# Four tile buffers instead of five, and the x and x2 groups taken one to two tile pairs later, in an eight-core graph network

## The chip, the cores and the metric

The kernel runs on the 8 cores of one Trainium2 chip. The cores do not talk to each other: each computes 512 of the 4096 output rows and reads everything it needs from memory. The metric is the device time of the slowest core, in microseconds. Before the change it is 560.33 us, the median of three runs (558.82 to 560.55).

## The reference, cut to what matters

```
# x, x2: 4096 x 128;  adj: 4096 x 4096, float32
x = x + gnn0(layernorm(x), x2, adj)   # ax = adj @ layernorm(x) and adj @ x2, then three
                                      # relu layers of 128 x 128 for each, and a merge
x = x + ffn0(layernorm(x))            # on the highest-scored half of the tokens
x = x + weights(adj) @ (layernorm(x) @ W + B)
x = x + moe(layernorm(x))             # 8 experts, the best 2 of each token
```

The change touches the first line only. There each matrix product is done as three products of rounded parts, `hi*hi + hi*lo + lo*hi`, so every operand has to be split into a high part (a rounding copy) and a low part (what the copy left over).

## The kernel before, in words

Each core computes the two products with the whole of `adj`, since the layers behind them need all rows. It takes `adj` in 128 **tile pairs** (512 KB, 128 x 1024 floats each). Pair n passes five stations, called here by their names in the code:

- SyncE (SP) issues its load into the buffer `raw[n % A1]`, A1 = 5 (L359). From pair 5 on it first waits until `lo` of pair n - 5 is done.
- ScalarE's `hi(n)` (L605) makes the high part `ahi[n % R1]`, R1 = 4. It waits for the load and, from pair 4 on, until TensorE is done with pair n - 4.
- VectorE's `lo(n)` (L890) subtracts and gives `alo[n % R1]`.
- TensorE multiplies: 12 matmuls of 512 columns (L1333 to L1335), six against x2 (branch 1) and then six against x (branch 0). These are called **unit n**.

The matrices x and x2 come in eight **groups** of four 128-row tiles. Groups 0 to 3 are loaded by themselves, 4 and 5 together and 6 and 7 together; the loads are called x load 0 to 5 (`XU`, L313) and x2 load 0 to 5 (`VM`, L317). Of x2 a group needs `x2_high` on ScalarE (L588) and `x2_low` on GpSimd (L444). Of x it needs, in a chain over three engines: the statistics on VectorE (`x_stats`, L907 and L910), the scale on GpSimd (`x_scale`, L433 to L437, the last of which, `nmr`, is the shift that ScalarE needs), the norm and the high part on ScalarE (`x1_high`: four of L596, then L599), and `x1_low` on GpSimd (L452). For group 0 VectorE does the norm itself (L1067).

The first 24 units alternate between two blocks of 512 output rows, so that they use x at half the pace: unit 4g is the first that needs group g, for g up to 5; groups 6 and 7 are first needed by units 24 and 26.

Every engine works strictly in the order in which its instructions are written, and a wait holds up all that is queued behind it. Small tables say behind which pair a group's work stands: `X_AT` and `X2_AT` for SP's loads, `X_STATS_AT` for VectorE, `X2_HIGH_AT` and `X1_HIGH_AT` for ScalarE. SP's one queue also carries, from pair 21 on, the row of small constants `rw` copied to all 128 partitions (L365, behind the load of pair 21), the weights `wp` (1.2 MB, L367 and L368, behind pair 22), and the tiles for the later sensitivity stage (`sens`, L324, behind pair 23 first), whose positions are fixed in pairs too.

Of the kernel before, what the change touches and what calls it, by code (L numbers as in the profile page):

```python
# [23 lines left out]
def build_program(nc, adj_tiles, x_in, x2_in, wpack_in, rows_in, moe_w1_in, moe_w2_in, sens_dram, parts_dram, out, cols, first_cols, rows):  # L24
# [5 lines left out]
    ALU = mybir.AluOpType  # L30
# [4 lines left out]
    D = P  # L35
# [4 lines left out]
    CT = CW // P  # L40
    U1 = 2
    NU1 = T // U1
    XG = [(0, 4), (4, 8), (8, 12), (12, 16), (16, 24), (24, 32)]
    XG_OF = [next(i for i, (a, b) in enumerate(XG) if a <= g * CT < b) for g in range(NC)]
# [1 line left out]
    HB = 4  # L46
    KEEP = N // 2 - 1
    EPS = 1e-5
    A1, R1 = 5, 4
    ALL1 = NC * NU1  # L50
    TINY = 1e-18
    SB = 3
# [35 lines left out]
    with ctx:  # L88
        def sb(name, shape, dt=f32):
            return ctx.enter_context(nc.sbuf_tensor(name, shape, dt))  # L90

        def sem(name):
            return ctx.enter_context(nc.semaphore(name))
# [13 lines left out]
        XU = sb("XU", [P, T, D])  # L107
# [4 lines left out]
        hT = sb("hT", [P, HB, CW])  # L112
# [11 lines left out]
        mv = sb("mv", [P, 2 * T, 2])  # L124
        rs_v = sb("rs_v", [P, 2 * T])
        rs_y = sb("rs_y", [P, 2 * T])
# [142 lines left out]
        x2hi_r, x2lo_r, x1n_r, x1hi_r, x1lo_r = sem("x2hi"), sem("x2lo"), sem("x1_norm"), sem("x1hi"), sem("x1lo")  # L269
        nmr1_ready, x_stat, rs1_ready = sem("nmr1_ready"), sem("x_stat"), sem("rs1_ready")  # L270
# [38 lines left out]
        def _(sp):  # L309
# [5 lines left out]
            def load_x2(i):  # L315
                a, b = XG[i]
                sp.dma_start(VM[:, a:b, :], x2_v[:, a:b, :]).then_inc(x2_in_s[i], 16)  # L317
# [26 lines left out]
            LOAD_AT, STORE_AT = sens_at((7, 11, 16)), sens_at((18, 24, 29))  # L344
            load_x(0)
            load_x2(0)
            X_AT, X2_AT = {1: 1, 4: 2, 6: 3, 9: 4, 15: 5}, {3: 1, 5: 2, 7: 3, 10: 4, 17: 5}
            for c in range(NC):
                for p in range(NU1):
                    n = c * NU1 + p  # L350
# [231 lines left out]
        def _(act):  # L582
# [5 lines left out]
                act.activation(xhi[1][:, s, :], VM[:, s, :], ACT.Copy).then_inc(x2hi_r, 1)  # L588

            def x1_high(g):  # L590
                act.wait_ge(nmr1_ready, XG_OF[g] + 1)
                if g >= 4:
                    act.wait_ge(x1lo_r, g - 3)
                for k in range(CT if g else 0):
                    t = g * CT + k
                    act.activation(hT[:, g % 4, k * D:(k + 1) * D], XU[:, t, :], ACT.Identity, bias=nmr[:, t:t + 1],  # L596
                                   scale=rs_y[:, t:t + 1]).then_inc(x1n_r, 1)
                act.wait_ge(x1n_r, CT * (g + 1))
                act.activation(xhi[0][:, g * CT:(g + 1) * CT, :], hT[:, g % 4, :], ACT.Copy).then_inc(x1hi_r, 1)  # L599
# [106 lines left out]
                    if n in WEIGHT_AT:  # L706
                        sensitivity(*WEIGHT_AT[n])

            X2_HIGH_AT, X1_HIGH_AT = {2: 1, 5: 2, 8: 3, 12: 4, 14: 5}, {3: 1, 7: 2, 10: 3, 13: 4, 15: 5}
            LATE_HIGH_AT = {21: 6, 23: 7}  # L710
            x2_high(0)
            for n in range(HALVED):
# [131 lines left out]
        def _(dve):  # L844
# [43 lines left out]
            def lo(n):  # L888
                dve.wait_ge(hi_ready, n + 1)
                dve.tensor_tensor(alo[n % R1][:, :], raw[n % A1][:, :], ahi[n % R1][:, :].bitcast(f32), ALU.subtract).then_inc(lo_ready, 1)  # L890
# [12 lines left out]
            def x_stats(i):  # L903
                a, b = XG[i]
                dve.wait_ge(x_in_s[i], 16)
                for t in range(a, b):
                    own.do(dve.bn_stats(bn6[:, t, :], XU[:, t, :]))  # L907
                own.wait()
                for t in range(a, b):
                    dve.bn_aggr(mv[:, t, :], bn6[:, t, :]).then_inc(x_stat, 1)  # L910
# [4 lines left out]
            def mask(g, s):  # L915
                if s < len(SENS[g]):
                    dve.wait_ge(sens_in[s], 16 * (g + 1))
                    dve.scalar_tensor_tensor(out=sens[s][:, :], in0=sens[s][:, :], scalar=1.0, in1=sens[s][:, :],  # L918
                                             op0=ALU.is_lt, op1=ALU.mult).then_inc(msk_ready, 1)

            def square(g, s):
                if s < len(SENS[g]):
                    dve.wait_ge(rec_done, SENS[g][s] + 1)
                    dve.scalar_tensor_tensor(out=sens[s][:, :], in0=sens[s][:, :], scalar=2.0, in1=sens[s][:, :],  # L924
                                             op0=ALU.subtract, op1=ALU.mult).then_inc(q_ready, 1)
# [10 lines left out]
            def stats_of(c):  # L936

                own.wait()
                for k in range(CT):
                    dve.bn_aggr(mv[:, k, :], bn6[:, k, :]).then_inc(stat_ready, 1)  # L940
# [7 lines left out]
            def norm_of(c):  # L948

                dve.wait_ge(stat_ready, CT * c)  # L950
                dve.wait_ge(rs_ready, c)
                norm(c)

            def state(c):
                dve.tensor_tensor(XU[:, tiles(c - 1), :], x3[:, :, :], VM[:, tiles(c - 1), :], ALU.add).then_inc(u_ready, 1)
                dve.wait_ge(u_ready, c)

            def router(c, scratch):
                own.link(dve.tensor_tensor(scratch, VM[:, tiles(c - 1), :], R("wr").unsqueeze(1).to_broadcast([P, CT, D]), ALU.mult))
                own.link(dve.tensor_reduce(out=rsum[:, :], in_=scratch, op=ALU.add, axis=AX))  # L960
                dve.tensor_tensor(wtok[:, tiles(c - 1)], rsum[:, :], R("br").to_broadcast([P, CT]), ALU.add).then_inc(w_ready, 1)
                dve.wait_ge(w_ready, c)

            def stats_before(c):
                for k in range(CT):
                    t = c * CT - CT + k
                    own.do(dve.bn_stats(bnx[:, t, :], XU[:, t, :]))
# [6 lines left out]
            def with_bias(c):  # L974

                dve.wait_ge(x1hi_r, NC)
                dve.wait_ge(x2lo_r, NC)
                own.do(dve.tensor_tensor(XU[:, tiles(c - 1), :], XU[:, tiles(c - 1), :], R("bm").unsqueeze(1).to_broadcast([P, CT, D]), ALU.add))

            def sums_low(c):  # L980
                for b in (1, 0):
                    dve.wait_ge(mhi_ready, 6 * c - 6 + 2 - b)
                    dve.tensor_tensor(mlo[b], MAIN[c - 1][b][:, :], mhi[b].bitcast(f32), ALU.subtract).then_inc(mlo_ready, 1)

            def layer_low(c, i):
                for b in (1, 0):
                    dve.wait_ge(mhi_ready, 6 * c - 6 + 2 * i + 2 - b)
                    dve.tensor_tensor(mlo[b], ms[:, b, :], mhi[b].bitcast(f32), ALU.subtract).then_inc(mlo_ready, 1)  # L988
# [11 lines left out]
            def first_pass(c):  # L1000
                for p in range(NU1):
                    n = c * NU1 + p
                    lo(n)
                    if n == NU1 + 1:
                        x_stats(5)
                    if n in NORM_AT:
                        norm_of(NORM_AT[n])
                    if n in STATE_AT:
                        state(STATE_AT[n])
                    if n in ROUTER_AT:  # L1010
                        router(ROUTER_AT[n], x3[:, :, :])
                    if n in STATS_AT:
                        stats_before(STATS_AT[n])
                    if n in SUMS_LOW_AT:
                        sums_low(SUMS_LOW_AT[n])
                    if n in LAYER_LOW_AT:
                        layer_low(*LAYER_LOW_AT[n])
                    if n in BIAS_AT:
                        with_bias(BIAS_AT[n])
                    if n in SQUARE_AT:  # L1020
                        square(*SQUARE_AT[n])
                    if n in MASK_AT:
                        mask(*MASK_AT[n])
                    if n in RESIDUAL_AT:
                        residual(RESIDUAL_AT[n])
                        stats_of(RESIDUAL_AT[n])
                    if n == NU1 + 10:
                        scale_first_layer()
# [29 lines left out]

                    dve.tensor_scalar(gnnw[b][0], gnnw[b][0], scale12[:, b:b + 1], None, ALU.mult).then_inc(w0_scaled, 1)

            X_STATS_AT = {1: 1, 4: 2, 7: 3, 9: 4}
            x_stats(0)
            dve.wait_ge(x2hi_r, 1)
            dve.tensor_tensor(xlo[1][:, 0:CT, :], VM[:, 0:CT, :], xhi[1][:, 0:CT, :].bitcast(f32), ALU.subtract).then_inc(x2lo_r, 1)
            dve.wait_ge(rs1_ready, 1)
            for t in range(CT):
                dve.tensor_scalar(hT[:, 0, t * D:(t + 1) * D], XU[:, t, :], mv[:, t, 0:1], rs_y[:, t:t + 1],  # L1067
                                  ALU.subtract, ALU.mult).then_inc(x1n_r, 1)
            for n in range(NU1):
                if n < HALVED:  # L1070
                    lo_halves(n)
                else:
                    lo(n)
                if n in X_STATS_AT:
                    x_stats(X_STATS_AT[n])
            for c in range(1, NC):
                first_pass(c)
            norm_of(NC - 1)
# [142 lines left out]
            for h in range(2):  # L1221
# [15 lines left out]
                for k in range(HT):  # L1237
                    t = h * HT + k
# [509 lines left out]
```

## Time and profile before

| | us |
|---|---|
| median of the runs | 560.33 |
| the profiled execution, its own time | 558.58 |
| its span on the slowest core (core 7), first to last instruction | 556.9 |
| spans of the eight cores | 553.4 to 556.9 |
| TensorE busy | 547.0 (98%) |
| VectorE busy | 407.4 (73%) |
| ScalarE busy | 346.8 (62%) |
| GpSimd busy | 188.7 (34%) |
| a load into `raw`, issue to landing, median of 127 | 6.9 |

All times in a trace count from the first instruction of the core. TensorE is PE, VectorE DVE, ScalarE ACT, GpSimd POOL, SyncE SP; "SPq" is SP's issuing of a DMA. The granted TensorE clock is full (1.000) on every core over the whole span. The profiled execution took 1.7 us longer than its longest span.

### The profile page before, as it was taken

What the parts mean: (1) busy time and instruction counts of PE and PEld (TensorE: products, weight loads), DVE (VectorE), ACT (ScalarE), POOL (GpSimd) and SP (SyncE); (2) the same over time, 40 slices, a digit from 0 to 9 for tenths busy, and PEclk for the clock granted to TensorE, in tenths of its full rate; (3) what the DMA queues carried; (4) which work ended last, traced back from release to release, by engine and by line L of the source; (5) the groups of instructions that cost most, each with busy time, mean ns of one, the idle gap of its engine ahead of it and who ended that gap; (6) DMA issues with size and microseconds to landing.
All of it is one profiled execution on the core that took longest, in us unless ns stands there. A gap on an engine that the chain in (4) does not pass through costs nothing.

```text
span 556.9 us, 7178 instructions; the slowest of 8 cores (553.4 to 556.9 us)
## 1 busy us (share of the span) xinstructions
PE 547.0 (98%) x2486; PEld 436.2 (78%) x2486; DVE 407.4 (73%) x773; ACT 346.8 (62%) x512; POOL 188.7 (34%) x175
## 2 busy tenths in 40 slices
PE   8799999999999999999999999999999999999997
PEld 4588878888888888888888888888866665889876
DVE  5565749977778888868786786667559878635897
ACT  3677568866766757756764864454336766728763
POOL 2576669211006042001123210521202341415784
PEclk9999999999999999999999999999999999999999
DMA  8888898899784988994999788895049800950000
GB/s 225 284 293 260 217 329 265 272 309 288 232 258 114 315 272 253 296 317 159 308 291 297 239 280 271 265 259 182 0 151 315 289 1 1 242 212 1 1 1 20
DMA packets 37317, 119.55 MB, mean 215 GB/s; under 512 B 4000, under 2 KB 4768, under 8 KB 37152
## 3 DMA queue, kind: packets, MB, share of 16 engines
q1 hardware_dynamic: 37280, 119.08, 68.6%
q8 instruction: 20, 0.33, 0.3%
q14 instruction: 17, 0.14, 0.1%
HBM read 102.03 MB, written 17.04 MB: 214 GB/s over the span
## 4 chain that ended last, share of the span: by engine, by line
PE 77%; DVE 8%; ACT 5%; DMA 4%; POOL 3%; issue 3%; SPq 1%; DVEq 0%; ACTq 0%; POOLq 0%
PE bank L1333 21%; PE bank L1335 21%; PE bank L1334 20%; PE bank L1517 5%; PE bank L1416 4%; PE bank L1383 3%; DMA VM<-x_dram 2%; DMA raw<-adj_tiles_dram 2%; ACT hT L596 2%; DVE alo L890 1%; DVE hfull L1253 1%; ACT ahi L605 1%; PE bank L1373 1%; POOL rs_y L435 1%; DVE hlo L1261 1%
## 5 line engine op out<-in xcount | busy, mean ns | idle before, releaser
L890 DVE TENSOR_TENSOR alo<-raw,ahi 128x1024 fp32r<-128x1024 f32 x127 | 170.9, 1354 | 96.6 <-ACT ahi L605 96.1
L1333 PE MATMUL bank<-ahi,xhi 128*128 128x512 f32 x512 | 202.2, 395 | 4.3 <-DVE alo L890 3.2
L605 ACT ACTIVATE ahi<-raw 128x1024 fp32r<-128x1024 f32 x127 | 133.4, 1056 | 114.5 <-PE bank L1335 103.5
L1334 PE MATMUL bank<-alo,xhi 128*128 128x512 f32 x512 | 199.5, 390 | 0.0
L1335 PE MATMUL bank<-ahi,xlo 128*128 128x512 f32 x512 | 199.3, 389 | 0.0
L1333 PEld LDWEIGHTS bank<-ahi,xhi 128*128 128x128 f32 x512 | 96.1, 188 | 27.4 <-DVE alo L890 5.4
L1335 PEld LDWEIGHTS bank<-ahi,xlo 128*128 128x128 f32 x512 | 96.1, 188 | 20.5
L1334 PEld LDWEIGHTS bank<-alo,xhi 128*128 128x128 f32 x512 | 96.2, 188 | 20.3 <-issue 0.7
L491 POOL TENSOR_SCALAR rs_v<-mv 128x4 f32<-128x4 f32 x7 | 4.2, 607 | 148.0 <-DVE mv L940 148.0
L515 POOL TENSOR_TENSOR phi<-stage,cp 128x512 fp32r<-128x512 f32 x16 | 22.8, 1428 | 87.1 <-DMA stage<-moe_w_dram 87.1
L578 POOL TENSOR_TENSOR hlo<-hfull,hhi 128x512 fp32r<-128x512 f32 (+1 forms) x24 | 31.2, 1324 | 9.7 <-ACT hhi L795 9.7
L1416 PE MATMUL bank<-hT,wp 128*128 128x512 f32 x64 | 29.5, 599 | 0.0
L1517 PE MATMUL bank<-wt,VM 128*128 128x256 f32 x128 | 28.5, 380 | 0.1
L517 POOL TENSOR_TENSOR plo<-stage,phi 128x512 fp32r<-128x512 f32 x16 | 27.3, 1704 | 1.3
L682 ACT ACTIVATE ms<-bank,wp 128x512 f32<-128x512 f32 x42 | 27.5, 673 | 0.0
L1517 PEld LDWEIGHTS bank<-wt,VM 128*128 128x128 f32 x128 | 23.9, 190 | 3.9 <-issue 0.9
L498 POOL TENSOR_TENSOR zp<-zT,zp 128x512 fp32r<-128x512 f32 x8 | 11.1, 1386 | 43.2 <-ACT zp L640 43.2
L649 ACT ACTIVATE hT<-bank,wp 128x512 f32<-128x512 f32 x32 | 19.9, 711 | 3.2 <-PE bank L1335 3.2
L918 DVE SCALAR_TENSOR_TENSOR sens<-sens 128x1024 f32<-128x1024 f32 x16 | 21.6, 1353 | 0.1
L924 DVE SCALAR_TENSOR_TENSOR sens<-sens 128x1024 f32<-128x1024 f32 x16 | 20.8, 1299 | 0.0
L618 ACT ACTIVATE sens<-sens,cb 128x1024 f32<-128x1024 f32 x16 | 18.3, 1142 | 3.6 <-DVE sens L918 3.6
L988 DVE TENSOR_TENSOR mparts<-ms,mparts 128x512 fp32r<-128x512 f32 x28 | 19.9, 752 | 0.0
(250 smaller groups left out, 812.4 us busy)
## 6 DMA issues: line engine op xcount, KB each, us to landing
raw<-adj_tiles_dram SPq DMA_DIRECT2D x127, 512.0 KB, 6.9
sens<-adj_tiles_dram SPq DMA_DIRECT2D x16, 512.0 KB, 7.5
sens_dram<-sens SPq DMA_DIRECT2D x16, 512.0 KB, 8.6
wt<-sens_dram SPq DMA_DIRECT2D x8, 1024.0 KB, 11.8
stage<-moe_w_dram SPq DMA_DIRECT2D x16, 256.0 KB, 7.1
parts_dram<-phi SPq DMA_DIRECT2D x16, 256.0 KB, 6.7
parts_dram<-plo SPq DMA_DIRECT2D x16, 256.0 KB, 7.5
w1hi<-parts_dram SPq DMA_DIRECT2D x4, 512.0 KB, 21.3
```

The source lines that it names most:

```text
L515: pool.tensor_tensor(hi, src, zero, ALU.add).then_inc(whi_ready, 1)
L517: pool.tensor_tensor(lo, src, hi.bitcast(f32), ALU.subtract).then_inc(wlo_ready, 1)
L578: pool.tensor_tensor(hlo[e % 2][:, k, h], hfull[e % 2][:, k, h], hhi[e % 2][:, k, h].bitcast(f32), ALU.subtract).then_inc(hlo_ready, 1)
L605: act.activation(ahi[n % R1][:, :], raw[n % A1][:, :], ACT.Copy).then_inc(hi_ready, 1)
L682: act.activation(ms[:, b, :], bank[2 + b][:, :], ACT.Relu, bias=wp[:, a:a + 1]).then_inc(m_ready, 1)
L890: dve.tensor_tensor(alo[n % R1][:, :], raw[n % A1][:, :], ahi[n % R1][:, :].bitcast(f32), ALU.subtract).then_inc(lo_ready, 1)
L918: dve.scalar_tensor_tensor(out=sens[s][:, :], in0=sens[s][:, :], scalar=1.0, in1=sens[s][:, :], op0=ALU.is_lt, op1=ALU.mult).then_inc(msk_ ...
L1333: pe.matmul(dst, whi, mhi, start=start, stop=False)
L1334: pe.matmul(dst, whi, mlo, start=False, stop=False)
L1335: return pe.matmul(dst, wlo, mhi, start=False, stop=stop)
L1416: pe.matmul(down_bank(f)[:, :], wp1[:, a:a + D], hidden(f)[:, k, :], start=k == 0, stop=k == HB - 1).then_inc(down_done, 1)
L1517: last = pe.matmul(bank[(2, 0)[h]][:, HALF[h]], VM[:, i * CT + t, :], wt[i][:, t, HALF[h]], start=i == 0 and t == 0, stop=i == NC - 1 and ...
```

## The change

The number of `raw` buffers goes from 5 to 4. Loads, statistics, norms and splits of the x and x2 groups move behind later pairs; the norm of x group 1 moves from ScalarE to VectorE, behind `lo(3)`.

```diff
-    A1, R1 = 5, 4
+    A1, R1 = 4, 4
...
-            X_AT, X2_AT = {1: 1, 4: 2, 6: 3, 9: 4, 15: 5}, {3: 1, 5: 2, 7: 3, 10: 4, 17: 5}
+            X_AT, X2_AT = {2: 1, 5: 2, 8: 3, 11: 4, 16: 5}, {3: 1, 6: 2, 9: 3, 12: 4, 18: 5}
...
             def x1_high(g):
-                act.wait_ge(nmr1_ready, XG_OF[g] + 1)
+                if g > 1:
+                    act.wait_ge(nmr1_ready, XG_OF[g] + 1)
...
-                for k in range(CT if g else 0):
+                for k in range(CT if g > 1 else 0):
...
-            X2_HIGH_AT, X1_HIGH_AT = {2: 1, 5: 2, 8: 3, 12: 4, 14: 5}, {3: 1, 7: 2, 10: 3, 13: 4, 15: 5}
+            X2_HIGH_AT, X1_HIGH_AT = {3: 1, 7: 2, 10: 3, 13: 4, 15: 5}, {4: 1, 7: 2, 11: 3, 14: 4, 15: 5}
...
-                    if n == NU1 + 1:
+                    if n == NU1 + 2:
                         x_stats(5)
...
-            X_STATS_AT = {1: 1, 4: 2, 7: 3, 9: 4}
+            X_STATS_AT = {2: 1, 5: 2, 8: 3, 11: 4}
...
+            def x_norm(g):
+                dve.wait_ge(rs1_ready, g + 1)
+                for k in range(CT):
+                    t = g * CT + k
+                    dve.tensor_scalar(hT[:, g, k * D:(k + 1) * D], XU[:, t, :], mv[:, t, 0:1], rs_y[:, t:t + 1],
+                                      ALU.subtract, ALU.mult).then_inc(x1n_r, 1)
+
+            x_norm(0)
...
+                if n == 3:
+                    x_norm(1)
```

SP's first loads before the change, from pair 0 (in two halves) to pair 6; XU is x, VM is x2, and the number behind raw is the buffer:

```order
L356 DMA raw0<-adj_tiles_dram 128x512
L357 DMA raw0<-adj_tiles_dram 128x512
L359 DMA raw1<-adj_tiles_dram 128x1024
L313 DMA XU<-x_dram 128x512
L359 DMA raw2<-adj_tiles_dram 128x1024
L359 DMA raw3<-adj_tiles_dram 128x1024
L317 DMA VM<-x2_dram 128x512
L359 DMA raw4<-adj_tiles_dram 128x1024
L313 DMA XU<-x_dram 128x512
L359 DMA raw0<-adj_tiles_dram 128x1024 [waits lo_ready]
L317 DMA VM<-x2_dram 128x512
L359 DMA raw1<-adj_tiles_dram 128x1024 [waits lo_ready]
```

And after it, the same stretch:

```order
L356 DMA raw0<-adj_tiles_dram 128x512
L357 DMA raw0<-adj_tiles_dram 128x512
L359 DMA raw1<-adj_tiles_dram 128x1024
L359 DMA raw2<-adj_tiles_dram 128x1024
L313 DMA XU<-x_dram 128x512
L359 DMA raw3<-adj_tiles_dram 128x1024
L317 DMA VM<-x2_dram 128x512
L359 DMA raw0<-adj_tiles_dram 128x1024 [waits lo_ready]
L359 DMA raw1<-adj_tiles_dram 128x1024 [waits lo_ready]
L313 DMA XU<-x_dram 128x512
L359 DMA raw2<-adj_tiles_dram 128x1024 [waits lo_ready]
L317 DMA VM<-x2_dram 128x512
```

Pair 2's load now goes out ahead of x load 1, and pair 4's is now the first that waits for a `lo`. ScalarE's queue from `hi(2)` to `hi(4)`, before:

```order
L605 ACTIVATE ahi2<-raw2 128x1024 [waits adj_in2]
L588 ACTIVATE xhi1<-VM 128x512 [waits x2_loaded1]
L605 ACTIVATE ahi3<-raw3 128x1024 [waits adj_in3]
L596 ACTIVATE hT<-XU,nmr,rs_y 128x128 [waits nmr1_ready]
L596 ACTIVATE hT<-XU,nmr,rs_y 128x128 x3
L599 ACTIVATE xhi0<-hT 128x512 [waits x1_norm]
L605 ACTIVATE ahi0<-raw4 128x1024 [waits unit_done,adj_in4]
```

After (its lines are numbered one higher):

```order
L606 ACTIVATE ahi2<-raw2 128x1024 [waits adj_in2]
L606 ACTIVATE ahi3<-raw3 128x1024 [waits adj_in3]
L588 ACTIVATE xhi1<-VM 128x512 [waits x2_loaded1]
L606 ACTIVATE ahi0<-raw0 128x1024 [waits unit_done,adj_in0]
L600 ACTIVATE xhi0<-hT 128x512 [waits x1_norm]
```

`hi(3)` no longer stands behind the high part of x2 group 1, nor `hi(4)` behind the norm of x group 1, which has left this queue.

## Rows read from the trace of the kernel before

**Rows 1.** Spans and granted clock of two of the cores.

```profile
core 1: 554.2 us, clock 1.000
core 7: 556.9 us, clock 1.000
```

**Rows 2.** Timeline, PE, core 7 (start us, us, what, idle before): first matmuls of units.

```profile
16.61 0.50 PE L1333 MATMUL bank<-ahi,xhi 128*128 128x512 f32 x1 [1.21 <-DVE alo L890]
...
21.18 0.50 PE L1333 MATMUL bank<-ahi,xhi 128*128 128x512 f32 x1 [1.55 <-DVE alo L890]
...
24.39 0.50 PE L1333 MATMUL bank<-ahi,xhi 128*128 128x512 f32 x1 [0.17 <-DVE alo L890]
...
35.40 0.39 PE L1333 MATMUL bank<-ahi,xhi 128*128 128x512 f32 x1
...
57.16 0.39 PE L1333 MATMUL bank<-ahi,xhi 128*128 128x512 f32 x1
...
79.38 0.50 PE L1333 MATMUL bank<-ahi,xhi 128*128 128x512 f32 x1 [0.30 <-DVE alo L890]
```

**Rows 3.** Timeline, ACT, core 7.

```profile
14.24 1.06 ACT L605 ACTIVATE ahi<-raw 128x1024 fp32r<-128x1024 f32 x1 [3.17 <-DMA raw<-adj_tiles_dram]
18.04 0.63 ACT L588 ACTIVATE xhi<-VM 128x512 fp32r<-128x512 f32 x1 [2.74 <-DMA VM<-x_dram]
```

**Rows 4.** DMA issues, us to landing, issued 3.58 (pair 2), 3.11 (x), 4.25, 6.07.

```profile
raw<-adj_tiles_dram SPq DMA_DIRECT2D x1, 512.0 KB, 10.6
...
XU<-x_dram SPq DMA_DIRECT2D x1, 256.0 KB, 9.0
...
raw<-adj_tiles_dram SPq DMA_DIRECT2D x1, 512.0 KB, 11.3
...
raw<-adj_tiles_dram SPq DMA_DIRECT2D x1, 512.0 KB, 13.2
```

**Rows 5.** The chain in order of time, core 7 (start us, us, what): 24 to 57 us.

```profile
24.33 0.79 DVE bn L907 x4
...
25.62 1.11 POOL rs_v L433
...
30.12 1.66 ACT hT L596 x4
...
33.96 1.09 POOL rs_v L433
...
41.48 1.11 POOL rs_v L433
...
46.59 1.66 ACT hT L596 x4
...
53.44 1.05 ACT ahi L605
...
54.52 2.36 DVE alo L890 x2
```

**Rows 6.** Timeline, SP, core 7: the issue of `rw`.

```profile
56.14 2.63 SPq L365 DMA_DIRECT2D rw<-rowpack_dram  x1
```

**Rows 7.** The chain again, core 7, 60 to 80 us: pair 23's load and `hi(24)`.

```profile
60.86 12.12 DMA raw<-adj_tiles_dram
...
76.70 1.05 ACT ahi L605
```

**Rows 8.** Windows of core 7: busy us per engine, then clock, DMA share, GB/s.

```profile
64.00:78.00 14.00, 14.00 (x63) 11.60 (x62) 4.65 (x4) 8.63 (x16) 7.14 (x5) 1.00 0.98 327
85.00:250.00 165.00, 164.99 (x758) 136.97 (x757) 133.55 (x175) 113.25 (x131) 39.53 (x28) 1.00 0.85 268
```

**Rows 9.** ACT's waits on core 7 from 80 to 390 us (total us, times, longest).

```profile
ACT ahi L605 <- PE bank L1335: 97.8, 74, 3.5
```

**Rows 10.** Timeline, POOL, core 7: the first step of `x_scale(1)`.

```profile
13.62 0.23 POOL L433 TENSOR_SCALAR rs_v<-mv 128x4 f32<-128x4 f32 x1 [6.22 <-DVE mv L910]
```

**Rows 11.** DMA issue of pair 23 on core 1, us to landing.

```profile
raw<-adj_tiles_dram SPq DMA_DIRECT2D x1, 512.0 KB, 10.0
```

More of the change, by code:

```diff
@@ L1064, in _ @@
             dve.tensor_tensor(xlo[1][:, 0:CT, :], VM[:, 0:CT, :], xhi[1][:, 0:CT, :].bitcast(f32), ALU.subtract).then_inc(x2lo_r, 1)
[L1065 to L1068, printed above, removed]
+            def x_norm(g):
[5 more added lines that the diff above has]
+            x_norm(0)
             for n in range(NU1):
```

## The prediction

> **What bounds the kernel now.** I read the spans of the cores first [rows 1]: core 7 sets the time and core 1 is 2.7 us shorter, both at full clock. TensorE is busy 98% of core 7's span, so only its idle time and its start can move the end. Then I looked for where TensorE waits in the first 90 us. Unit 2 starts at 16.61 behind a wait of 1.21, unit 3 at 21.18 behind 1.55, unit 4 at 24.39 behind 0.17, and then none waits until unit 24, at 79.38 behind 0.30; each time for a `lo` [rows 2]. Units 8 and 16 start at 35.40 and 57.16, which is (57.16 - 35.40) / 8 = 2.72 us a unit. Behind that, from 85 to 250, TensorE is busy 164.99 of 165.00 us [rows 8]. What the change is worth is therefore the shift of unit 24, the last that waits, and not the sum of the earlier gains.
>
> The chain of waits says who made the `lo` late. At the start it is the loads: `hi(2)` waits 3.17 for its pair, and the high part of x2 group 1, which stands ahead of `hi(3)` in ScalarE's queue, waits 2.74 for its own load until 18.04 [rows 3]. From 24 to 57 us the chain walks through the x groups: statistics, GpSimd's scale, ScalarE's norm, and then the next group [rows 5]. It ends in `lo(16)` and `lo(17)`. From there it goes into a load of 12.12 us, that of pair 23, which lands at 72.98, and then `hi(24)` at 76.70 [rows 7]. The DMA engines are 98% busy there, at 327 GB/s [rows 8]: a backlog that begins with `rw`, issued at 56.14, and the weights behind it [rows 6].
>
> **The change part by part, on core 7.**
>
> *The first loads.* Pair 2 is issued at 3.58 and lands 10.6 later, at 14.2; x load 1, issued at 3.11, lands at 12.1 [rows 4]. They change places. Pair 2 then lands between 12.1 (at its neighbour's time) and 14.2 (no gain); I take 13.0, as it is the larger. With `hi` 1.06 [rows 3] and `lo` 2.36 / 2 = 1.18 [rows 5], unit 2 starts at 15.3 instead of 16.61. Pair 3, issued at 4.25, lands 11.3 later, at 15.6 [rows 4], but now nothing with a later load stands ahead of `hi(3)`: 15.6 + 1.1 + 1.2 gives unit 3 at about 18.1, not 21.18.
>
> *Pair 4 and the fourth buffer.* Its load went out at 6.07 and landed 13.2 later, at 19.3 [rows 4]. It must now wait for `lo(0)`, at 10.0. It still has the same bytes ahead of it, so I keep 19.3: `hi` to 20.4, `lo` about 1.5 beside GpSimd, unit 4 at 21.9 instead of 24.39, a gain of 2.5. Were it to take its old 13.2 from the new issue, it would land at 23.2 and unit 4 would start near 25.8, 1.4 late; that is the other bound. The norm of x group 1 leaves ScalarE (four pieces, 1.66, as those of [rows 5]) for VectorE, where it ends before `lo(4)` can start; I cost it at nothing, covered by pair 4's load, and at most 1.1 if that cover is gone.
>
> *x group 2.* Its statistics now follow `lo(5)` instead of `lo(4)`. `hi(5)` runs from about 20.9, `lo(5)` ends near 23.2, the statistics take 1.3 (24.33 to 25.62, [rows 5]), so the scale starts at 24.5 instead of 25.62. Before, the scale's start at 25.62 led to the norm at 30.12 and, with the high part, `hi(8)` and `lo(8)` behind it, to 34.96: 9.3 later. This queue is unchanged, so unit 8 starts at 24.5 + 9.3 + 0.1 = 33.9 instead of 35.40. The gain falls to 1.5.
>
> *x groups 3 and 4.* Before, GpSimd started group 3's scale as soon as it was free, at 33.96. The statistics of group 3 now stand behind `lo(8)`: 33.8 + 1.3 = 35.2, so 1.2 to 1.3 later. GpSimd carries this on: group 4's scale 41.48 becomes 42.8 and its norm on ScalarE 46.59 becomes 47.9. From that norm to `hi(16)` it was 53.44 - 46.59 = 6.85 [rows 5], with `hi(14)` in between; `hi(14)` now goes ahead, which saves about 1.0: `hi(16)` at 53.8, `lo(16)` done at 56.0. Unit 16 starts at 56.1 instead of 57.16: a gain of 1.0.
>
> *The backlog.* `rw` stands behind the load of pair 21. With five buffers this waits for `lo(16)`, with four for `lo(17)`. `lo(17)` is done at 56.1 + 1.2 = 57.3, so `rw` goes out near 57.6 instead of 56.14, 1.5 later, although TensorE is 1.0 ahead. The loads behind it are the same in the same order. Pair 23 landed 72.98 - 56.14 = 16.8 after `rw`; it now lands at 74.5. Unit 24 started 79.38 - 72.98 = 6.4 after that landing, through `hi(23)`, the last x group and `hi(24)`, an order that the change leaves; it now starts at 80.9. TensorE arrives early and waits: unit 24 could have started at 56.1 + 8 x 2.72 = 77.9. The bounds of this term: 0 if the backlog only ends when its bytes have passed and the later start is made up, and 2.4 if it moves with pair 20's load, whose issue goes from 53.7 (behind `lo(15)`) to 56.1 (behind `lo(16)`). I take 1.5, by the row of `rw`.
>
> The Trainium skill (DMA: Bandwidth & Descriptors, Queues, rings and completion order) says that each DMA engine takes the descriptors of one issuing queue in ring order. By that rule pair 23 can't pass `rw` and the weights, and the forecast stands; by the opposite, a load that takes only its own time, pair 23 would be early and there would be no late unit 24. The 12.12 of [rows 7] against the 6.9 that the page gives as the median of these loads agrees with the rule.
>
> *The rest.* Behind unit 24 all loads go out one unit later. `hi` waits there for TensorE, 74 times, and never for a load [rows 9]; it starts three units ahead of its use, 3 x 2.72 - 2.3 = 5.9 us to spare, and the load a further 2.72 + 5.9 before that. Against the page's median of 6.9 nothing shows: 0.
>
> **The sum.** 558.58 + 1.5 = 560.1 for the profiled execution. That lies 1.75 under the median, 560.33, so the time that I predict for the median is 560.33 + 1.5 = 561.8. Differences under 0.3% (1.7 us) can't be told from no change here. Core 1 has the same terms but starts 2.7 better, so core 7 and its like decide.
>
> **The rivals.**
>
> *Slower, 562.7.* The DMA engines run short of orders between 42 and 56 us with four buffers, as pairs 16 to 20 each wait for one more `lo`. The backlog then starts with pair 20 and moves by 2.4, pair 23 lands at 75.4, unit 24 starts at 81.8. For it: the saturation of [rows 8]; what is not moved before `rw` is moved in it. Against it: the window of [rows 8] begins long behind pair 20's issue, and the many small packets of `rw` stand between. It decides from a landing of pair 23 past 74.7 (72.98 + 1.7).
>
> *Faster, 558.8.* The backlog is shorter. On core 1 pair 23 took 10.0 [rows 11], not 12.12; with its issue 1.5 later, at 62.4, core 7 would see it at 72.4 and start unit 24 at 78.8, 0.6 early (559.7); 0.9 less of backlog still, and TensorE runs through from unit 16 and starts it at 77.9, 1.5 early (558.8). More than 1.7 needs unit 16 earlier as well. Against it: core 1 got its good service while core 7 was behind.
>
> *Nothing moves, 560.3.* GpSimd's first step of a scale took 0.23 alone [rows 10] and 1.11 beside VectorE's `lo` (25.62, [rows 5]). With the statistics moved, the three scale steps may fall clear of the `lo`s; if two groups save 0.8 each, `rw` goes out at 56.0, and pair 23 lands as before. In the new order too a run of two or three `lo`s stands behind each statistic, so I give it little.
> The Trainium skill (SBUF — State Buffer, Who interferes with whom) has a rule for this: a VectorE operation with two SBUF inputs and a GpSimd operation that reads SBUF exclude each other for their whole length. By it the scale is dear wherever `lo`s run back to back; the 1.11, 1.09 and 1.11 of the three first steps in [rows 5] agree.
>
> **How the numbers follow.** The forecast has 0.40, of which 0.12 lies past +0.3%; the slower rival 0.29; the faster one 0.19, of which 0.12 past -0.3%; nothing moves 0.12. Slower 0.41, the same 0.28 + 0.07 + 0.12 = 0.47, faster 0.12. The likeliest case alone spans 560.6 to 562.6. The range, 559.0 to 563.6, takes in most of the faster case, the bound of 2.4 and part of the 1.7 over which the three runs spread.
>
> **What would show it.** Right: unit 4 near 21.9, unit 8 near 33.9, `rw` issued near 57.6, pair 23 landing near 74.5, and a wait of 2 to 3 us in all ahead of units 23 and 24 on core 7. Wrong: unit 24 within 0.5 us of 77.9, or any wait of `hi` for a load behind 90 us, or a unit 16 later than 57.2.

## The result and the profile after

Seven runs of the changed kernel took 562.13 to 565.37 us, median 563.29; the kernel before took 560.33 in its seven runs beside them (558.82 to 561.08). The ratio is 1.0063, with a 95% interval of 1.0043 to 1.0083: slower by 3.0 us. A second set of the same change, run as an experiment (below), gave 1.005 [1.0037, 1.0063]. The forecast was 561.8.

The profiled execution of the changed kernel took 562.72 us. First its page: the span, the busy engines, and three groups of instructions.

```profile
span 561.0 us, 7177 instructions; the slowest of 8 cores (556.1 to 561.0 us)
...
PE 549.1 (98%) x2486; PEld 437.7 (78%) x2486; DVE 412.7 (74%) x777; ACT 345.7 (62%) x508; POOL 188.6 (34%) x175
...
L891 DVE TENSOR_TENSOR alo<-raw,ahi 128x1024 fp32r<-128x1024 f32 x127 | 167.1, 1324 | 93.0 <-ACT ahi L606 92.4
L1340 PE MATMUL bank<-ahi,xhi 128*128 128x512 f32 x512 | 202.8, 396 | 6.3 <-DVE alo L891 5.3
L606 ACT ACTIVATE ahi<-raw 128x1024 fp32r<-128x1024 f32 x127 | 133.6, 1057 | 118.3 <-PE bank L1342 88.2
```

The cores one by one (span, mean granted TensorE clock):

```profile
core 1: 556.6 us, clock 1.000
...
core 3: 561.0 us, clock 0.997
core 4: 560.6 us, clock 0.997
...
core 7: 559.9 us, clock 0.997
```

Against [rows 1] core 7 is 3.0 longer and core 1 2.4 longer. The page shows 5.3 us of waiting for `lo` on the slowest core and 98% of TensorE's time as busy, as before; busy time itself went up by 2.1 us with the same 2486 matmuls, and three cores have a clock of 0.997, where all had 1.000 before. Both are explained further down.

Where is the time lost? The unit starts of core 7, with the same columns as [rows 2] (start us, us, what, idle before):

```profile
15.52 0.39 PE L1340 MATMUL bank<-ahi,xhi 128*128 128x512 f32 x1
...
18.24 0.39 PE L1340 MATMUL bank<-ahi,xhi 128*128 128x512 f32 x1
...
21.54 0.50 PE L1340 MATMUL bank<-ahi,xhi 128*128 128x512 f32 x1 [0.42 <-DVE alo L891]
...
33.59 0.50 PE L1340 MATMUL bank<-ahi,xhi 128*128 128x512 f32 x1 [0.88 <-DVE alo L891]
...
56.60 0.50 PE L1340 MATMUL bank<-ahi,xhi 128*128 128x512 f32 x1 [0.31 <-DVE alo L891]
...
78.19 0.50 PE L1340 MATMUL bank<-ahi,xhi 128*128 128x512 f32 x1 [2.01 <-DVE alo L891]
...
82.34 0.64 PE L1340 MATMUL bank<-ahi,xhi 128*128 128x512 f32 x1
```

These are units 2, 3, 4, 8, 16, 23 and 24. Unit 4 is 2.85 us ahead of before, unit 8 1.81, unit 16 0.56. Unit 23 then waits, and unit 24 starts at 82.34 instead of 79.38: 2.96 late. From there on core 7 loses nothing: 559.9 - 82.34 = 477.6, and before it was 556.9 - 79.38 = 477.5. That holds for every core within 0.3 us except core 4 (478.4). So in this execution the start of unit 24 is nearly the whole account; that it is not so in every run comes further down. Over the eight cores it is:

| start of unit 24, us, core | 0 | 1 | 2 | 3 | 4 | 5 | 6 | 7 | mean |
|---|---|---|---|---|---|---|---|---|---|
| before | 79.03 | 76.70 | 77.14 | 79.24 | 76.13 | 79.11 | 76.20 | 79.38 | 77.87 |
| changed | 80.83 | 79.20 | 79.12 | 83.60 | 82.17 | 79.99 | 78.73 | 82.34 | 80.75 |

The mean moves by 2.9 us, the median of the runs by 3.0. Unit 16 started 0.5 us later in the mean (55.9 to 56.5); the rest of the shift arises between units 16 and 24.

The late load is the one that the prediction named. SP's queue on core 7, then the chain of waits (start us, us, what), to be held against [rows 6] and [rows 7]:

```profile
58.08 0.59 SPq L365 DMA_DIRECT2D rw<-rowpack_dram  x1
...
63.04 1.33 SPq L359 DMA_DIRECT2D raw<-adj_tiles_dram  x1
```

```profile
43.19 1.12 POOL rs_v L433
...
48.33 1.67 ACT hT L597 x4
...
54.24 1.05 ACT ahi L606
...
63.04 12.76 DMA raw<-adj_tiles_dram
75.80 0.02 issue
75.82 1.07 ACT ahi L606
...
78.15 0.04 issue
78.19 0.50 PE bank L1340
```

`rw` goes out at 58.08 instead of 56.14, and pair 23 lands at 75.80 instead of 72.98. On the mean of the cores pair 23 lands 4.1 us later (70.2 to 74.3).

The landing moves for two reasons, and the trace separates them: `rw` goes out later, and more bytes have to pass between it and the landing of pair 23. The stretch from the one to the other on core 7, before (columns: busy us per engine, then clock, DMA share, GB/s):

```profile
56.14:72.99 16.85, 16.85 (x76) 13.97 (x75) 9.66 (x22) 7.18 (x11) 8.81 (x7) 1.00 0.90 242
```

and changed:

```profile
58.08:75.80 17.72, 17.72 (x79) 14.38 (x77) 8.44 (x21) 6.96 (x10) 8.84 (x7) 1.00 0.97 244
```

The rate is the same. Before, 242 x 16.85 = 4.1 MB passed in this stretch, and in the changed kernel 244 x 17.72 = 4.3 MB. So of the 2.8 us on core 7 some 1.9 are the later `rw` and 0.9 the larger amount that was still to pass. In the mean of the cores it is 3.1 (`rw` at 54.9, then 58.0) and 1.0 (15.3, then 16.3 us from `rw` to the landing), 4.1 together.

What is late can also be seen in the bytes moved by a fixed time. The first 66 us of cores 7 and 4, before:

```profile
0.00:66.00 66.00, 60.87 (x257) 45.84 (x257) 41.56 (x96) 40.28 (x61) 38.02 (x53) 1.00 0.85 253
...
0.00:66.00 66.00, 63.73 (x269) 48.52 (x270) 40.94 (x97) 42.32 (x63) 42.10 (x54) 1.00 0.88 278
```

and changed:

```profile
0.00:66.00 66.00, 61.37 (x258) 46.20 (x259) 40.10 (x100) 37.36 (x53) 36.41 (x52) 1.00 0.90 243
...
0.00:66.00 66.00, 62.58 (x261) 46.88 (x262) 41.08 (x100) 38.77 (x56) 36.88 (x52) 1.00 0.90 246
```

By then core 7 has moved (253 - 243) x 66 = 0.66 MB less and core 4 2.1 MB less, though the busy share of the DMA engines is higher. Core 4, which was ahead of core 7, loses the most: its `rw` goes out 4.2 us later (53.3 to 57.5), and pair 23 lands 6.5 later (69.1 to 75.6).

### The profile page after: what moved, and what is told of

Same layout as the page of the kernel before. It is cut to its first block, busy times and chain, and to the rows that moved or that the text cites. A ratio compares the mean times of both kernels' runs of the same rounds, so it can differ in the third digit from the quotient of the medians.

```text
span 561.0 us, 7177 instructions; the slowest of 8 cores (556.1 to 561.0 us)
## 1 busy us (share of the span) xinstructions
PE 549.1 (98%) x2486; PEld 437.7 (78%) x2486; DVE 412.7 (74%) x777; ACT 345.7 (62%) x508; POOL 188.6 (34%) x175
## 3 DMA queue, kind: packets, MB, share of 16 engines
q1 hardware_dynamic: 37280, 119.08, 69.5%
## 4 chain that ended last, share of the span: by engine, by line
PE 86%; DVE 5%; DMA 4%; ACT 2%; issue 1%; SPq 0%; POOL 0%; ACTq 0%; DVEq 0%
PE bank L1340 24%; PE bank L1341 23%; PE bank L1342 23%; PE bank L1524 5%; PE bank L1423 4%; DMA raw<-adj_tiles_dram 4%; PE bank L1390 3%; DVE alo L891 1%; PE bank L1380 1%; ACT ahi L606 1%; DVE hlo L1268 1%; ACT hT L597 1%; PE bank L1432 1%; ACT hhi L779 0%; ACT hfull L775 0%
## 5 line engine op out<-in xcount | busy, mean ns | idle before, releaser
L891 DVE TENSOR_TENSOR alo<-raw,ahi 128x1024 fp32r<-128x1024 f32 x127 | 167.1, 1324 | 93.0 <-ACT ahi L606 92.4
L1342 PEld LDWEIGHTS bank<-ahi,xlo 128*128 128x128 f32 x512 | 96.5, 189 | 20.5
L517 POOL TENSOR_TENSOR plo<-stage,phi 128x512 fp32r<-128x512 f32 x16 | 29.2, 1828 | 1.3
L989 DVE TENSOR_TENSOR mparts<-ms,mparts 128x512 fp32r<-128x512 f32 x28 | 28.8, 1069 | 0.0
```

What stands on the lines that cost most here:

```text
L517: pool.tensor_tensor(lo, src, hi.bitcast(f32), ALU.subtract).then_inc(wlo_ready, 1)
L1342: return pe.matmul(dst, wlo, mhi, start=False, stop=stop)
```

## The experiments

All times are of runs on the same chips as runs of the kernel before; the ratio is to it. "Early part" stands for: pair 2 ahead of x load 1, `hi(3)` ahead of x2 group 1, group 1's statistics behind `lo(2)` and its norm on VectorE. "Later groups" stands for the places of groups 2 to 5.

**The change again, unaltered.**

> The changed kernel itself once more, beside the three others. If its loss holds on this chip: ratio 1.004 to 1.008, the waits ahead of units 23 and 24 together 1.5 us or more on at least three cores, and at least one of the slowest cores with a stretch at half clock before 100 us. If the first reading was a chip's peculiarity: 1.002 or less.

563.19 us, 1.005 [1.0037, 1.0063]. The loss is there in a second set. In the profile the starts of unit 24 are 80.45 in the mean, the last at 84.44. On its slowest core, core 1 (562.1 us), some 2.5 us more are lost behind unit 24: from there to the end it takes 480.1, where the kernel before took 477.3 to 477.7.

**Which part costs: the buffers.** In the changed kernel:

```
-    A1, R1 = 4, 4
+    A1, R1 = 5, 4
```

> The changed kernel with five buffers again and everything else as changed. Theory A (the loads run short: with four buffers each load goes out one lo later, the DMA engines idle more ahead of the backlog, and pair 23 lands late): the loss goes, pair 23 lands within 0.7 us of 73.0 on core 7, unit 24 starts before 80.0, the ratio to the kernel before is 0.997 to 1.001. Rival B (the places of the x groups make the loss, since the scale of group 3 starts 1.2 us later and everything behind it): it stays, unit 24 near 82, ratio 1.004 to 1.007.

559.6 us, 1.001 [0.9999, 1.0022]. And only the buffers, in the kernel before:

```
-    A1, R1 = 5, 4
+    A1, R1 = 4, 4
```

> The kernel before with four buffers and nothing else changed. Theory A: it carries the whole loss or more, as it lacks the early gains: pair 23 lands at 75 to 76, unit 24 starts at 82 or later, ratio 1.004 to 1.009. Rival B: ratio 0.998 to 1.002.

560.25 us, 1.002 [1.0008, 1.0033]. Neither part alone gives the loss of 0.5 to 0.6%. The first run came out as theory A had it, the second at the upper edge of rival B: each theory holds for a part.

**Which part costs: the later groups.** In the changed kernel, four buffers kept:

```
-            X_AT, X2_AT = {2: 1, 5: 2, 8: 3, 11: 4, 16: 5}, {3: 1, 6: 2, 9: 3, 12: 4, 18: 5}
+            X_AT, X2_AT = {2: 1, 4: 2, 6: 3, 9: 4, 15: 5}, {3: 1, 5: 2, 7: 3, 10: 4, 17: 5}
...
-            X2_HIGH_AT, X1_HIGH_AT = {3: 1, 7: 2, 10: 3, 13: 4, 15: 5}, {4: 1, 7: 2, 11: 3, 14: 4, 15: 5}
+            X2_HIGH_AT, X1_HIGH_AT = {3: 1, 5: 2, 8: 3, 12: 4, 14: 5}, {4: 1, 7: 2, 10: 3, 13: 4, 15: 5}
...
-                    if n == NU1 + 2:
+                    if n == NU1 + 1:
...
-            X_STATS_AT = {2: 1, 5: 2, 8: 3, 11: 4}
+            X_STATS_AT = {2: 1, 4: 2, 7: 3, 9: 4}
```

> The changed kernel (four buffers, group 1 as changed) with groups 2 to 5 back at their places of before: loads, statistics, high parts. If the places of these groups cost what the runs so far say beside the buffers (ratio of the changed kernel 1.006, of four buffers alone 1.002), this comes back to four buffers alone or better: group 3's scale starts near 33, unit 16 near 55 on every core, pair 23 lands 1 us earlier than in the changed kernel, ratio 1.001 to 1.003. If the loss is all in the buffers: 1.005 to 1.007.

557.63 us, 0.9978 [0.996, 0.9995], below both of the ranges expected: the later groups cost more than was thought, and the early part gives more. The same with `A1 = 5`:

> The same with five buffers: only the order of pair 2's load, hi(3) ahead of x2 group 1, and group 1's norm on VectorE are left of the change. The early gains (unit 4 at 21 to 22) then reach unit 16 at 54.5 to 55.5, but pair 23's load still ends near 71 to 73: unit 24 at 77 to 79.4, ratio 0.995 to 1.000. If the early gains are worth nothing at all behind the backlog: 0.999 to 1.001.

557.15 us, 0.9957 [0.9944, 0.997]. This kernel is faster than before and than the changed one. `rw` goes out on core 7 at 53.84, and the stretch in which TensorE of the changed kernel waited for x groups (0.88 at unit 8, above) has no wait left:

```profile
53.84 0.43 SPq L365 DMA_DIRECT2D rw<-rowpack_dram  x1
```

```profile
24.00:56.00 32.00, 32.00 (x143) 26.34 (x142) 21.65 (x45) 23.70 (x37) 21.53 (x19) 1.00 0.90 279
```

The last start of unit 24 over the cores is 76.87, 2.5 earlier than the last one before. Together:

| early part in, ratio to before | four buffers | five buffers |
|---|---|---|
| later groups changed | 1.0063 and 1.005 | 1.001 |
| later groups as before | 0.9978 | 0.9957 |

With the later groups as before, a fourth instead of a fifth buffer costs 0.2%, with the early part (0.9978 against 0.9957) and without it (1.002). With the later groups changed it costs 0.4 to 0.5%. The later groups cost 0.5% with five buffers and 0.7 to 0.9% with four. The early part alone is a gain of 0.4%. The two intervals of the second row overlap, so that the 0.2% rests on both pairs of kernels together.

Where this comes from can be read from one profiled execution of each (us):

| | unit 16, mean | `rw` issued, mean | pair 23 lands, mean | unit 24, mean | waits from unit 16 to 24, mean | unit 24, last core |
|---|---|---|---|---|---|---|
| before | 55.9 | 54.9 | 70.2 | 77.9 | 0.2 | 79.4 |
| five buffers, early part only | 54.3 | 52.6 | 67.6 | 76.1 | 0.0 | 76.9 |
| four buffers, early part only | 54.2 | 53.8 | 69.5 | 76.4 | 0.4 | 77.1 |
| five buffers, later groups changed | 56.7 | 57.0 | 71.9 | 78.9 | 0.4 | 80.8 |
| four buffers, later groups changed (the change) | 56.5 | 58.0 | 74.3 | 80.7 | 2.5 | 83.6 |

The waits are what unit 24 comes later behind unit 16 than the 8 x 2.72 = 21.8 us of matmuls; in the last row some 0.4 of them is the half clock of two cores, told further down. With four buffers the landing comes 15.7 to 16.6 us behind the issue of `rw` (16.6 with four buffers alone), with five 14.9 to 15.3. Against the second row, four buffers instead of five delay the landing of pair 23 by 1.9, the later groups by 4.3, and both by 6.7: the delays nearly add up. The waits don't: 0.4, 0.4 and 2.5. TensorE reaches unit 24 no sooner than its matmuls allow, and a later landing costs nothing until that slack is used up. This is how two parts that look cheap by themselves are dear together.

**The norm on VectorE.** Put back on ScalarE, in the changed kernel:

```
-                if g > 1:
+                if g > 0:
...
-                for k in range(CT if g > 1 else 0):
+                for k in range(CT if g else 0):
...
-                if n == 3:
-                    x_norm(1)
```

> The changed kernel with the norm of x group 1 back on ScalarE (four pieces ahead of its high part, behind hi(4)). Both theories: unit 4 moves by under 0.5 us, unit 5 or 8 by up to 1.0, and since unit 24 waits for pair 23's load the total stays within 0.5 us of the changed kernel: ratio 1.004 to 1.008.

561.62 us, 1.0049 [1.0033, 1.0066]. Unit 4 starts at 20.5 to 22.2 on the cores, 21.2 in the mean, against 21.1 to 21.9 and one at 25.5 in the changed kernel; the time doesn't show a difference. The same edit in the faster kernel:

> Five buffers, later groups as before, and the norm of group 1 on ScalarE again, so that only the order of pair 2's load and of hi(3) is left. If VectorE's norm is what holds lo(4) now (unit 4 at 20.5 to 21 without it, 21.1 to 21.9 with it): unit 4 is 0.6 earlier than with the norm on VectorE, and since ScalarE then has 1.65 us more ahead of hi(5), unit 8 is within 0.4: ratio 0.994 to 0.997.

558.67 us, 0.9977 [0.9968, 0.9985]. That is 0.2% worse than 0.9957, but the two were measured on different chips and the ends of the intervals touch. The mean start of unit 4 is 21.9 against 21.4, of unit 8 33.8 against 32.6 and of unit 24 77.5 against 76.1. So the expectation missed here, in the time and in unit 8: the norm on VectorE seems to be worth up to 0.2% where nothing behind it swallows the gain.

**Is it the issue of `rw`?** In the changed kernel `rw` and the weights go out one pair earlier:

```
-                    if n == 21:
+                    if n == 20:
                         sp.dma_start(rw[:, :], rows_in[0, :].partition_broadcast(P)).then_inc(rw_in, 16)
-                    if n == 22:
+                    if n == 21:
```

> The changed kernel with the loads of rw and wp one pair earlier (behind pairs 20 and 21), so that rw goes out behind lo(16) as before. If the issue of rw sets the end of the backlog, as the prediction had it: rw at about 56.9, pair 23 lands 1.2 to 1.5 earlier than in the changed kernel, ratio to the kernel before 1.003 to 1.004. If it is the order flow from pair 16 on (the bytes that have still to pass): pair 23 moves by under 0.5, ratio 1.005 to 1.007.

562.19 us, 1.0052 [1.0034, 1.007]. `rw` went out 1.9 us earlier than in the changed kernel (56.1 in the mean of the cores) and pair 23 landed 1.5 earlier (72.8), as expected if the issue of `rw` counts; but the time did not follow. The edit also puts the weights ahead of pair 22, which the expectation overlooked. On core 3 the weights now stand ahead of pair 22, whose load is the first of the two issued from 60.12 and takes 13.2; TensorE waits for it:

```profile
58.42 0.43 SPq L367 DMA_DIRECT2D wp<-wpack_dram  x1
58.89 1.18 SPq L368 DMA_DIRECT2D wp<-wpack_dram  x1
60.12 2.74 SPq L359 DMA_DIRECT2D raw<-adj_tiles_dram  x2
```

```profile
75.75 0.50 PE L1340 MATMUL bank<-ahi,xhi 128*128 128x512 f32 x1 [2.83 <-DVE alo L891]
```

The wait has moved from unit 23 to unit 22. So this run does not decide between its two theories: the landing of pair 23 speaks for the first, and the time is set by another load.

**Is it the weights in that queue?** In the changed kernel the weights go behind pair 26 instead of 22 (and what scales them, four pairs later on VectorE):

```
-                    if n == 22:
+                    if n == 26:
                         sp.dma_start(wp1[:, :], wpack_in[:, 0:first_cols]).then_inc(wp_in, 16)
...
-                    if n == NU1 + 10:
+                    if n == NU1 + 14:
                         scale_first_layer()
```

> The changed kernel with the weights wp (1.2 MB) loaded behind pair 26 instead of 22, and VectorE's first use of them four pairs later. If pair 23 is late because these bytes and rw stand ahead of it in one queue: it lands 3 to 4 us earlier (1.2 MB at about 330 GB/s), unit 24 starts with no wait near 78.4, the ratio to the kernel before is 0.995 to 0.999. If the four buffers starve the loads by themselves, whatever stands ahead: waits of 1 us or more stay ahead of units 22 to 24, ratio above 1.002.

559.84 us, 1.0007 [0.9997, 1.0017]: the loss against the kernel before is gone, but the gain that was expected on top of it (0.995 to 0.999) did not come. Pair 23's load on core 7 (issue row: what, KB, us to landing), issued at 61.70:

```profile
raw<-adj_tiles_dram SPq DMA_DIRECT2D x1, 512.0 KB, 6.5
```

It lands at 68.2 instead of 75.8, though `rw` itself went out at 57.60, and no core loses more than 0.3 us from unit 20 to 24. The moved weights now stand ahead of pair 27. On core 1, the slowest of the profiled execution, its load went out at 72.95 and took 12.4, and TensorE waited for unit 27 and then had 3.4 us at half clock:

```profile
87.74 0.50 PE L1340 MATMUL bank<-ahi,xhi 128*128 128x512 f32 x1 [2.15 <-DVE alo L891]
```

From unit 24 on this core lost 4.2 us against the kernel before. With the faster order of the groups the same move changes nothing (557.65 us, 0.9954 [0.9939, 0.9969], against 0.9957), since without it no core waited there for more than 0.1 us:

> Five buffers, group 1 as changed, the later groups as before, and wp behind pair 26: no wait between unit 8 and unit 33, unit 24 at 76.5 to 77.5 on all cores, ratio 0.992 to 0.996. If another wait takes the place of the one removed (the weights late for the first layer, about unit 34), it is not faster than 0.998.

Units 20 to 24 ran without a wait on every core, but unit 24 started at 76.3 to 79.1 and not at 76.5 to 77.5.

**Group 3's statistics one pair earlier** (behind `lo(7)`, in the changed kernel):

```
-            X_STATS_AT = {2: 1, 5: 2, 8: 3, 11: 4}
+            X_STATS_AT = {2: 1, 5: 2, 7: 3, 11: 4}
```

> The changed kernel with the statistics of x group 3 behind lo(7) instead of lo(8), nothing else. By the prediction's own step (they hold up GpSimd's chain by 1.2 us): group 3's scale starts 1.2 us earlier (33.6 on a core like core 7), unit 16 is 1.0 earlier, rw and pair 23 follow by 1.0 each, ratio 0.001 to 0.002 below the changed kernel's. If the chain is held by something else: unit 16 within 0.3 of the changed kernel's and the same ratio.

562.64 us, 1.004 [1.0022, 1.0057]. The scale of group 3 started at 32.5 instead of 35.1 in the mean, `rw` 2.2 earlier and unit 24 2.4 earlier in the profiled run. The ratio is lower than that of the change (1.005, 1.0063), but the intervals overlap: inconclusive in time. By its trace the step does what the prediction said of it, and more: on core 7 the scale of group 3 is 2.5 earlier, where 1.2 was expected.

**The reading of `rw`.** It reads one row of memory for all 128 partitions. Here it reads 128 repeated rows, laid out in memory beforehand:

```
-                        sp.dma_start(rw[:, :], rows_in[0, :].partition_broadcast(P)).then_inc(rw_in, 16)
+                        sp.dma_start(rw[:, :], rows_in[:, :]).then_inc(rw_in, 16)
```

> The changed kernel with rw loaded from 128 equal rows in memory (the row repeated when the inputs are laid out) instead of one row read by all partitions. If that one-row read is what slows the backlog's start (the kernel before moved only 63 to 84 GB/s on cores 0, 3 and 7 from 60 to 62.5 us): rw lands 2 to 4 us after pair 21 at most, pair 23 lands 2 to 3 us earlier, ratio 1.000 to 1.003. If only the bytes count (150 KB): pair 23 moves by under 0.7, ratio as the changed kernel's.

562.81 us, 1.0055 [1.0033, 1.0076]. `rw` landed 6.2 us after its issue instead of 7.8 and pair 23 some 2 us earlier in the mean of the profiled run, as expected if the read counts, but the time is not different from the change's. In the profiled run, which has the median time, the slowest core lost 4 us behind unit 24 (481.6 from there to the end), and that hides what was won ahead of it. Whether the form of this read costs anything stays open.

## Why the prediction was wrong, point by point

*The first loads, pair 4, group 2: right.* Unit 2 was forecast at 15.3 and started at 15.52, unit 3 at 18.1 and 18.24, unit 4 at 21.9 and 21.54, unit 8 at 33.9 and 33.59. Pair 2 landed at 12.04, the lower bound that the prediction gave, not 13.0. Pair 4 landed at 17.25, issued at 10.5: neither bound, and the better for it.

*Groups 3 and 4: right.* Group 4's scale was forecast at 42.8 and stood at 43.19, its norm at 47.9 and 48.33, `hi(16)` at 53.8 and 54.24, unit 16 at 56.1 and 56.60. These four are each 0.4 to 0.5 late. Group 3's scale itself started early (34.83, forecast 35.2), but one of its steps (L435 of the changed kernel) took 1.87 against 1.04 before.

*The backlog: the right mechanism, mis-sized.* The sum had one term, +1.5. On core 7 `rw` went out at 58.08 (57.6 forecast) and pair 23 landed 17.7 behind it (16.8 taken over from before): 75.80 instead of 74.5, a shift of 2.8. On the mean of the cores the shift is 4.1. The step that failed is "the loads behind it are the same in the same order", from which the prediction kept the 16.8 us. It should not have kept it: in the changed kernel 4.3 MB had to pass behind `rw` instead of 4.1, which took 0.9 us more. The other 0.5 of the miss is `rw` itself, which goes out 1.9 later and not 1.5, since unit 16 is 0.5 later than forecast. So the term +1.5 measured 2.8 on core 7, 1.9 + 0.9, and 4.1 in the mean of the cores, 3.1 + 1.0. The upper bound of 2.4 was too small as well. That the issue of `rw` matters is borne out: it carries the larger part of the shift, and in the two runs that sent it out about 2 us earlier (`rw` and the weights one pair earlier; group 3's statistics one pair earlier) pair 23 landed 1.5 and 2.7 earlier. That the 1.2 MB of weights ahead of pair 23 are what makes a wait out of it is shown by the run that moved them behind it; moved ahead of pair 22 they make pair 22 late instead. They stood in the same place before the change, so they explain how dear the backlog is, and not why it comes later.

The Trainium skill (DMA: Bandwidth & Descriptors, Queues, rings and completion order) says that on each DMA engine the descriptors of one issuing queue are consumed in ring order. The runs agree: pair 23 takes 12.76 us with the weights ahead of it and 6.5 with them behind.

*"Core 1 has the same terms but starts 2.7 better, so core 7 and its like decide": wrong.* This is the second step that failed, and it makes the difference between core 7 and the mean. The cores that were ahead before had little to win from the earlier loads: unit 4 starts 0.9 earlier on core 1 and 0.5 on core 4, against 2.9 on core 7. The later statistics cost them more: the scale of group 3 starts 2.8 and 3.1 later than before, against 0.9 on core 7. So unit 16 is 0.6 and 1.6 later there, and not earlier, and `rw` goes out 3.4 and 4.2 later. Core 4 was the first at unit 24 before (76.13) and the third-latest after (82.17), behind this wait at unit 23:

```profile
77.95 0.80 PE L1340 MATMUL bank<-ahi,xhi 128*128 128x512 f32 x1 [2.58 <-DVE alo L891]
```

In the seven runs of the changed kernel the slowest core was core 3 twice, core 4 twice, core 1 twice and core 7 once. The time is the maximum over eight cores; a wait that had room on the good ones no longer has it.

*A term that the prediction lacked: the clock.* Before, the granted clock was full on every core until the last microsecond of the span. Core 7's windows in the changed kernel around unit 24, and core 4's (columns as above):

```profile
79.60:83.00 3.40, 3.40 (x10) 2.46 (x9) 2.41 (x2) 1.98 (x3) 3.25 (x3) 0.50 0.88 280
...
77.50:81.00 3.50, 3.05 (x7) 2.45 (x8) 1.06 (x2) 3.47 (x7) 3.04 (x3) 0.51 0.77 241
```

TensorE runs for 3.4 us at half clock, 1.2 instead of 2.4 GHz: on core 7 from 1.4 us behind the end of the wait for unit 23, on core 4 from 0.5 us ahead of it. Twelve matmuls need 2.72 us in full clock [rows 2]; from unit 23 to 24 core 7 took 4.15, and from 24 to 28 it took 11.21 instead of 10.88. That is 1.43 + 0.33 = 1.8 us. Not all of it is lost on core 7: `lo(24)` ended at 82.12, so at full clock unit 24 would have started at about 82.2 all the same, and the clock cost it 0.1 there and 0.33 behind. Half a clock is dear only where no further wait absorbs it, as on core 3: its pair 1 landed late, TensorE waited 2.64 for unit 1 and then ran it at half clock, so that unit 2 came 4.45 us later instead of 2.72:

```profile
15.57 0.67 PE L1340 MATMUL bank<-ahi,xhi 128*128 128x512 f32 x1 [2.64 <-DVE alo L891]
```

```profile
15.50:19.00 3.50, 3.43 (x8) 2.70 (x9) 3.44 (x11) 2.23 (x4) 0.95 (x1) 0.53 0.76 238
```

On core 3 this is 1.7 of the 2.1 us by which the busy time rose. The Trainium skill (TensorE: Matmul & The Clock Gate, Terms) puts the penalty at the time below full rate times the part of the clock that is missing: 3.4 x 0.5 = 1.7, an estimate. The 1.8 of core 7 agrees.

The loss does not need the clock, though. With the norm back on ScalarE (1.0049) no core of the profiled execution had a stretch at half clock before its last microsecond, and over the four runs it was 0.25 cores a run that had a mean clock of 0.9975 or less.

*The rest, "nothing shows: 0": right for core 7, wrong in its reason.* The prediction named "any wait of `hi` for a load behind 90 us" as a sign against it, and there are such waits. ScalarE on core 7 from 80 to 390 us (total us, times, longest), to be held against [rows 9]:

```profile
ACT ahi L606 <- PE bank L1342: 80.1, 61, 3.5
ACT ahi L606 <- DMA raw<-adj_tiles_dram: 16.1, 9, 2.7
```

Nine waits of up to 2.7 us, where there were none before. The four other kernels with five buffers have none to four such waits on a core, those with four buffers three to 21. TensorE lost nothing by them on core 7. They can reach it: in the run with four buffers alone, on core 0, three `hi` wait between 95 and 102 us (the middle one 2.49), ScalarE and VectorE come late to the other work in their queues, and TensorE waits:

```profile
99.12 1.06 ACT L605 ACTIVATE ahi<-raw 128x1024 fp32r<-128x1024 f32 x1 [2.49 <-DMA raw<-adj_tiles_dram]
```

```profile
109.36 0.50 PE L1333 MATMUL bank<-mparts,gparts 128*128 128x512 f32 x1 [1.04 <-DVE mparts L988]
```

That the second follows from the first was not tried by itself; the order of the rows suggests it. All profiled executions together say how often it happens. From unit 24 to the end the cores of the five kernels with five buffers took 477.2 to 478.2 us, 40 cores in all. With four buffers 20 of 72 cores took more than that, up to 481.8. So the fourth buffer also costs time behind unit 24, on a few cores, other ones in each execution, and the maximum over eight cores picks it up. How much of the 0.2% of the buffers it makes is not shown.

*The rivals.* "Slower, 562.7" had its point of decision at a landing past 74.7, and 75.80 is past it; its start of unit 24, 81.8, is nearer to the 82.34 than the forecast's 80.9. Its reason was half right: more is left to move when `rw` goes out, but the DMA share did not fall (0.90 against 0.85 in the first 66 us of core 7). It had 0.29 of the chances, the forecast 0.40. "Faster" and "nothing moves" both needed `rw` or pair 23 early, and neither came.

## What to carry to other kernels

When a queue is in order, cost a later load by the shift of the issue and by the bytes that then remain ahead of the load that is waited for; and look for the large transfer in that queue that nobody needs yet, as moving it can take the wait away. Look then at what stands behind its new place: here pair 27 was late on one core. Cost two changes that both delay loads together: here they came to 0.2% and 0.5% against the best version, and to 0.9 to 1.1% together. And judge by all the cores, since a maximum over eight takes its time from whichever one ran into the wait.

## What of the hardware was unexpected

A single wait of TensorE of 2 to 3 us amid full work can come with 3.4 us at half clock: on core 7 with 2.01 (from 79.6), on core 4 with 2.58 (from 77.5), on core 3 with 2.64 (from 15.5). It need not. The waits of 1.21 and 1.55 in [rows 2] had none, and neither had this one on core 0 of the changed kernel, nor one of 3.45 on core 3 in the run with 128 rows for `rw` (at 238.3):

```profile
76.83 0.50 PE L1340 MATMUL bank<-ahi,xhi 128*128 128x512 f32 x1 [2.41 <-DVE alo L891]
```

The count of cores with a mean clock of 0.9975 or less, per run, was 3.1 in the changed kernel and 3.0 in its repetition, against 1.1 to 2.0 in the runs of the kernel before beside the experiments, 0.4 in the version with five buffers and the later groups as before, and 0.25 in the changed kernel with the norm on ScalarE, which is as slow as the change. Which wait is followed by half clock, and which is not, the runs do not settle.
